# A two-batch transformer kernel on one core: the first batch's heads are weighed on GpSimd inside the attention, and projected and routed in its last ten steps

## The diff under test

- `split_maxima` moves from VectorE (two operations) to GpSimd (three).
- GpSimd weighs groups 0 to 13 during phases 18 to 30, with powers for reciprocals and roots, and scales the first batch; VectorE weighs the last two groups.
- From step 246 of 256 the first batch is turned, projected, added, normed and sent through the router inside the loop; its slots and its 16 scatters follow at the end of the attention. The second batch comes after that.
- The rows of tokens for the expert tiles are loaded eight tiles ahead instead of four, into eight buffers, by an unrolled loop; a tile's weights are loaded once the up projections that used their buffer are done, not after the product behind them.
- At the start x comes before the identity, cosines and sines come by ScalarE's queue, the first two chunks are projected before the last two are turned, V goes to other banks, and the first group of keys and queries is waited for in halves.
- In the third block the GELU layer is ordered anew, with the second router's work between.

The diff, cut to its core (VectorE's code before for weighing, which the change mostly moves, is left out, as are declarations):

```diff
--- before.py
+++ after.py
...
 OUT_STEP = 3
 EVAC_AT = (1, 0)
 QH = QT // 2
+TURN_AT = STEPS - 10
+PROJECT_AT = TURN_AT + 1
+POS_BANK = ((3, 7), (5, 7))
 AA = (0, 2, 3, 1)
...
 XB = 4
...
             sp.dma_start(X[:, TPC * c:TPC * (c + 1), :],
                          a["x"].rearrange("b (t p) d -> p (b t) d", p=P)[:, TPC * c:TPC * (c + 1), :]).then_inc(in_x[c], 16)
+        load_x(0)
         sp.dma_start(ident[:], a["ident"]).then_inc(in_id, 16)
-        load_x(0)
         for j, n in enumerate(("Wq", "Wk")):
             sp.dma_start(wqkv[:, j, :], a[n]).then_inc(in_w, 16)
-        sp.dma_start(cosT[:], a["cos"]).then_inc(in_tab, 16)
-        sp.dma_start(sinT[:], a["sin"]).then_inc(in_tab, 16)
...
+                                 .rearrange("k g d t -> k (g d) t")).then_inc(kq_loaded[u] if g else half_loaded[aa // 2], 16)
...
-        def load_weights0(b, t):
-            e = sp.value_load(tile_e[0:1, bass.ds(t, 1)], min_val=0, max_val=E0 - 1)
+        def load_weights0(t):
+            e = sp.value_load(tile_e[0:1, t:t + 1], min_val=0, max_val=E0 - 1)
             for y, n in enumerate(("W1a", "W1b")):
-                sp.dma_start(W1[:, b, y, :], a[n][bass.ds(e, 1)].rearrange("e d f -> (e d) f")).then_inc(w1t_loaded[b], 16)
-        def load_tile0(b, t):
-            s = sp.value_load(tile_s[0:1, bass.ds(t, 1)], min_val=0, max_val=R0 + T0 - 1)
-            sp.dma_start(XE0[:, b, :], xslots0.rearrange("(t p) w -> t p w", p=P)[bass.ds(s, 1)]
-                         .rearrange("t p w -> (t p) w")).then_inc(s0_loaded[b], 16)
+                sp.dma_start(W1[:, t % XB, y, :], a[n][bass.ds(e, 1)].rearrange("e d f -> (e d) f"))\
+                    .then_inc(w1t_loaded[t % XB], 16)
...
-        for b in range(XB):
-            load_tile0(b, b)
-        with sp.Fori(0, T0 // XB - 1) as i:
-            for b in range(XB):
-                sp.wait_ge(g0_done, i * XB + (b + 1))
-                load_tile0(b, i * XB + (XB + b))
-                load_weights0(b, i * XB + (XB + b))
-        for t in range(T0 - T0 % XB, T0):
-            sp.wait_ge(g0_done, t - XB + 1)
-            load_tile0(t % XB, t)
-            load_weights0(t % XB, t)
+        for t in range(XD):
+            load_tile0(t)
+        for t in range(XB, T0):
+            sp.wait_ge(ab0_ready, 2 * (t - XB + 1))
+            load_weights0(t)
+            if t + XD - XB < T0:
+                sp.wait_ge(g0_done, t - XB + 1)
+                load_tile0(t + XD - XB)
...
-                           empty[:, 0:RW].unsqueeze(1).to_broadcast([P, n, RW])).then_inc(y0_scattered[b], 16)
+        def split_maxima(p):
+            pool.wait_ge(sm_taken, UNITS * (p + 1))
+            if p >= 2:
+                pool.wait_ge(st_ready, ST_AT["shift", p - 2, 0, 0] + 1)
+            t = TM[p % 2]
+            pool.tensor_scalar(t[:, :, :, MAXROW], mx[p % 2][:], -1.0, None, ALU.mult).then_inc(m_hi, 1)
+            pool.wait_ge(m_hi, 3 * p + 1)
+            pool.tensor_tensor(mlow[:], mx[p % 2][:], t[:, :, :, MAXROW], ALU.add).then_inc(m_hi, 1)
+            pool.wait_ge(m_hi, 3 * p + 2)
+            pool.tensor_scalar(t[:, :, :, MAXROW + 1], mlow[:], -1.0, None, ALU.mult).then_inc(m_hi, 1)
+            pool.wait_ge(m_hi, 3 * p + 3)
+            pool.sem_inc(tm_ready, 1)
...
                             dst[:, :], bass.IndirectOffsetOnAxis(ap=idx[:, t, k:k + 1].bitcast(U32), axis=0),
                             XI[:, t, k, :], None, bounds_check=slots - 1, oob_is_err=False).then_inc(scattered, 16)
+        for p in range(2):
+            split_maxima(p)
+        flat = orows.rearrange("r d -> (r d)").rearrange("(p c) -> p c", p=P)
+        for b in range(EB):
+            w = 2 * N // EB
+            pool.dma_start(flat[:, w * b:w * (b + 1)], zeros).then_inc(y_scattered[b], 16)
+        for b in range(XB):
+            lo, hi = R0 + T0 * b // XB, R0 + T0 * (b + 1) // XB
+            n = hi - lo
+            pool.dma_start(xslots0.rearrange("(t p) w -> p t w", p=P)[:, lo:hi, :],
+                           empty[:, 0:RW].unsqueeze(1).to_broadcast([P, n, RW])).then_inc(y0_scattered[b], 16)
+        chain = Chain(pool, pool_step)
+        def norm_view(lo, hi):
+            return NRM.rearrange("p (q m d) -> p q m d", q=QT, d=8)[:, :, 4 * lo:4 * hi, :]
+        def weights_of_heads(lo, hi):
+            pool.wait_ge(st_taken, ST_AT["out", 2 * hi - 1, 0, 0] + 1)
+            n = 4 * (hi - lo)
+            o = OT[:, :, lo:hi, :, :].rearrange("p q g a v -> p q (g a) v")
+            rv = rden[:].rearrange("p (q m) -> p q m", q=QT)[:, :, 4 * lo:4 * hi]
+            chain(pool.tensor_tensor(rv, o[:, :, :, 2 * HD], negs[:, 0:1].unsqueeze(2).to_broadcast([P, QT, n]), ALU.pow))
+            r2 = rv.rearrange("p q (m s) -> p q m s", s=2)[:, :, :, 1]
+            chain(pool.tensor_scalar(r2, r2, lams[:, 4:5], None, ALU.mult))
+        def weigh_heads(lo, hi):
+            n = 4 * (hi - lo)
+            o = OT[:, :, lo:hi, :, :].rearrange("p q g a v -> p q (g a) v")
+            rv = rden[:].rearrange("p (q m) -> p q m", q=QT)[:, :, 4 * lo:4 * hi]
+            nr = norm_view(lo, hi)
+            chain(pool.tensor_tensor(nr, o[:, :, :, 0:2 * HD], rv.unsqueeze(3).to_broadcast([P, QT, n, 8]), ALU.mult))
+            n2 = nr.rearrange("p q (m s) d -> p q m s d", s=2)
+            A = TMP[:].rearrange("p (q m d) -> p q m d", q=QT, d=8)[:, :, 2 * lo:2 * hi, :]
+            chain(pool.tensor_tensor(A, n2[:, :, :, 0, :], n2[:, :, :, 1, :], ALU.add))
+            sq, half = n2[:, :, :, 0, :], n2[:, :, :, 1, :]
+            chain(pool.tensor_tensor(sq, A, A, ALU.mult))
+            chain(pool.tensor_tensor(half[:, :, :, 0:4], sq[:, :, :, 0:4], sq[:, :, :, 4:8], ALU.add))
+            chain(pool.tensor_tensor(half[:, :, :, 4:6], half[:, :, :, 0:2], half[:, :, :, 2:4], ALU.add))
+            dst = ssq[:].rearrange("p (q m) -> p q m", q=QT)[:, :, 2 * lo:2 * hi]
+            chain(pool.tensor_tensor(dst, half[:, :, :, 4], half[:, :, :, 5], ALU.add))
+        def scales_of_heads():
+            chain(pool.tensor_scalar(rms0[:], ssq[:].rearrange("p (q m) -> p q m", q=QT)[:, :, 0:NH],
+                                     1.0 / (2 * HD), EPS, ALU.mult, ALU.add))
+            chain(pool.tensor_tensor(rms0[:], rms0[:], negs[:, 1:2].unsqueeze(2).to_broadcast([P, QT, NH]), ALU.pow))
+        def scale_heads():
+            A = TMP[:].rearrange("p (q b h d) -> p q b h d", b=NB, h=NH, d=8)[:, :, 0]
+            chain(pool.tensor_tensor(A, A, rms0[:].unsqueeze(3).to_broadcast([P, QT, NH, 8]), ALU.mult))
+            pool.sem_inc(tok_ready, 2)
+        for p in range(2, PHASES):
+            split_maxima(p)
+            if p == 18:
+                pool.wait_ge(lam_ready, 1)
+                pool.wait_ge(rows_stored, 24 * 16)
+                weights_of_heads(0, 8)
+            if p == 19:
+                weigh_heads(0, 4)
+            if p == 20:
+                weigh_heads(4, 8)
+            if p == 21:
+                scales_of_heads()
+            if p == 22:
+                scale_heads()
+            if p == 26:
+                weights_of_heads(8, 12)
+            if p == 27:
+                weigh_heads(8, 12)
+            if p == 30:
+                weights_of_heads(12, 14)
+                weigh_heads(12, 14)
+                pool.sem_inc(heads_weighed, 1)
+        for c in range(2):
+            t = slice(TPC * c, TPC * (c + 1))
+            pool.wait_ge(var_ready, c + 1)
+            pool.tensor_scalar(std[:, 0, t], mv[:, t, 1], EPS, None, ALU.add)
+            chain(pool.tensor_scalar(std[:, 1, t], mv[:, t, 1], 1.0 + EPS_FFN, EPS_FFN * EPS, ALU.mult, ALU.add))
+            pool.tensor_tensor(rstd[:, :, t], std[:, :, t], negs[:, 1:2].unsqueeze(2).to_broadcast([P, 2, TPC]), ALU.pow)\
+                .then_inc(std_ready, 1)
+        for c in range(2):
+            t = slice(TPC * c, TPC * (c + 1))
+            pool.wait_ge(tok_ready, c + 3)
+            for k in range(2):
+                ins = pool.tensor_copy(XI[:, t, k, 0:P], XS[:, t, :])
+            ins.then_inc(xi0_ready, 1)
...
-        for j in range(2 * NC):
+        def project_qk(j):
             c, w = divmod(j, 2)
+            pe.wait_ge(xT_copied, NC if j > 4 else c + 1)
             if j >= 4:
                 pe.wait_ge(qk_taken, j - 3)
             for y in range(2):
                 ins = pe.matmul(BK[2 * (j % 4) + y], wq2[:, 2 * w + y, :], XT[:, C * c:C * (c + 1)],
                                 start=True, stop=True)
             ins.then_inc(qk_ready, 1)
-        pe.wait_ge(in_wo, 32)
-        for c in range(NC):
-            pe.wait_ge(qk_taken, 2 * NC)
+        def project_v(c):
             for k in range(TPC):
                 t = TPC * c + k
-                ins = pe.matmul(BK[4 + c][:, P * k:P * (k + 1)], XT[:, P * t:P * (t + 1)], wqkv[:, 2, :],
+                ins = pe.matmul(BK[c][:, P * k:P * (k + 1)], XT[:, P * t:P * (t + 1)], wqkv[:, 2, :],
                                 start=True, stop=True)
```

(244 more changed lines are left out.)

179 lines of the change are left out of this document (66 added, 113 removed).

## What the kernel has to compute

```python
q = rope(x @ Wq), k = rope(x @ Wk)             # 2H = 32 maps of depth 4
probs = softmax(q k^T * scaling)               # float32, b x 32 x 1024 x 1024
w = probs[:, :, 0] - lam * probs[:, :, 1]
attn = w @ v                                   # 16 heads x 8
attn = attn * rsqrt(mean(attn**2) + EPS) * subln_g * (1 - LAMBDA_INIT)
x = layernorm(x + attn @ Wo)

xn = x * rsqrt(mean(x*x) + eps) * ln_w
vals, idx = top_k(xn @ Wg + bg, 2)             # 8 experts of width 512
out = sum_e w_e * ((silu(xn @ W1a_e + b1a_e) * (xn @ W1b_e + b1b_e)) @ W2_e + b2_e)
x = layernorm(x + out)

x = layernorm(x + conv_pooled_attention_gelu(x))
vals, idx = top_k(softmax(x @ router_w + router_b), 2)   # 16 experts of width 176
x = layernorm(x + shared_mlp(x) + routed_mlps(x))
```

## Baseline

| | us |
|---|---|
| time, median of 3 runs | 1185.06 |
| lowest and highest | 1181.86, 1187.63 |
| the profiled execution | 1180.17 |
| its span | 1178.3 |
| TensorE busy | 1001.4 (85%) |
| VectorE busy | 914.1 (78%) |
| ScalarE busy | 769.4 (65%) |
| GpSimd busy | 205.5 (17%) |

### Its profile

How to read it: one execution, slowest core, us unless ns; L and a number is a source line. 1 busy time by engine, 2 the same in 40 slices (tenths; PEclk the granted TensorE clock), 3 DMA queues, 4 the chain that set the end, 5 groups by cost and what they waited for, 6 DMA issues and landing times.

```text
span 1178.3 us, 23143 instructions
## 1 busy us (share of the span) xinstructions
PE 1001.4 (85%) x8512; PEld 464.6 (39%) x8544; DVE 914.1 (78%) x1433; ACT 769.4 (65%) x1524; POOL 205.5 (17%) x207
## 2 busy tenths in 40 slices
PE   6599999999999999999999995369998466868990
PEld 3212222222222222222222224268897444635660
DVE  6889999999999999999999976726665686553335
ACT  2249999999999999999999994223333643431333
POOL 8210000000000000000000000642333230173662
PEclk9669999999999999999999997569999696878995
DMA  4498960000000000000000003146665200012423
GB/s 124 138 237 214 159 101 15 1 15 14 16 1 15 15 15 1 15 14 12 5 15 2 1 1 90 43 122 209 203 202 153 86 23 1 6 39 51 131 73 107
DMA packets 83469, 79.08 MB, mean 67 GB/s; under 512 B 10122, under 2 KB 66847, under 8 KB 83367
## 3 DMA queue, kind: packets, MB, share of 16 engines
q1 hardware_dynamic: 77271, 65.97, 22.3%
q0 software_dynamic: 6096, 11.71, 3.3%
HBM read 46.99 MB, written 33.04 MB: 68 GB/s over the span
## 4 chain that ended last, share of the span: by engine, by line
PE 58%; DVE 11%; ACT 10%; issue 8%; SPq 7%; POOL 3%; DMA 3%; POOLq 0%; ACTq 0%; DVEq 0%
PE PVp L744 21%; PE ST L733 19%; ACT E L1111 8%; PE SM L1025 3%; SPq L469 3%; POOL xslots L585 2%; PE SM L691 2%; DVE mx L1414 2%; PE ST L1035 2%; PE ST L718 2%; SPq L472 2%; SPq L467 1%; PE ST L905 1%; SPq L473 1%; DVE XS L1495 1%
## 5 line engine op out<-in xcount | busy, mean ns | idle before, releaser
L1414 DVE TENSOR_REDUCE mx<-SM 128x1 f32<-128x1024 f32 x512 | 591.9, 1216 | 41.2 <-PE SM L691 41.2
L1111 ACT ACTIVATE E<-ST 128x512 f32<-128x512 f32 x1024 | 552.9, 601 | 52.6 <-PE ST L733 40.8
L691 PE MATMUL SM<-KG,QG 64*128 64x512 bf16 x1024 | 332.5, 392 | 6.1 <-DVE mx L1414 3.7
L733 PE MATMUL ST<-Q,KG 64*128 64x512 bf16 x1024 | 324.9, 385 | 6.0 <-ACT E L1111 5.3
L744 PE MATMUL PVp<-E,Vw 128*32 128x256 f32 x4096 | 321.9, 392 | 0.4 <-ACT E L1111 0.4
L585 POOL DMA_INDIRECT xslots<-XI,idx x64 | 63.7, 996 | 758.5 <-DVE idx L1567 739.1
L733 PEld LDWEIGHTS ST<-Q,KG 64*128 64x128 bf16 x1024 | 67.8, 93 | 232.9 <-ACT E L1111 196.6
L744 PEld LDWEIGHTS PVp<-E,Vw 128*32 128x32 f32 x4096 | 84.5, 108 | 190.0 <-ACT E L1111 175.0
L691 PEld LDWEIGHTS SM<-KG,QG 64*128 64x128 bf16 x1024 | 65.4, 94 | 38.5 <-DVE mx L1414 38.0
L872 PE MATMUL SM<-XT,W 128*128 128x128 f32 x624 | 77.4, 278 | 0.0
L872 PEld LDWEIGHTS SM<-XT,W 128*128 128x128 f32 x624 | 73.9, 194 | 0.0
(11 more groups left out here) (304 smaller groups left out, 975.6 us busy)
## 6 DMA issues: line engine op xcount, KB each, us to landing
W<-in_W1a SPq DMA_DIRECT2D x39, 256.0 KB
W<-in_W1b SPq DMA_DIRECT2D x39, 256.0 KB
xslots<-XS SPq DMA_DIRECT2D x4, 2064.0 KB, 34.7
xslots<-XS SPq DMA_DIRECT2D x1, 3096.0 KB, 14.3
QG<-qrows SPq DMA_DIRECT2D x64, 48.0 KB
KG<-krows SPq DMA_DIRECT2D x64, 48.0 KB
XE<-xslots SPq DMA_DIRECT2D x39, 64.5 KB, 2.4
VF<-xslots SPq DMA_DIRECT2D x16, 129.0 KB, 2.4
```

Source lines behind the costliest of these rows:

```text
L691: ins = pe.matmul(SM[n % 2][:, C * h:C * (h + 1)], QG[g % GB][r, P * qt:P * (qt + 1)], KG[g % GB][r, aa % 2, C * h:C * (h + 1)], start=Tru ...
L733: pe.matmul(bank[:], KG[g % GB][r, aa % 2, P * k:P * (k + 1)], Q2[p % 2][r, :], start=True, stop=True).then_inc(st_ready, 1)
L1111: act.activation(E[s % NE][:, aa, :], ST[n % 3][:], ACT.Exp).then_inc(st_taken, 1)
L1414: dve.reduce_max(mx[p % 2][:, m // 4, aa:aa + 1], SM[n % 2][:], AX).then_inc(sm_taken, 1)
```

## A guess before measuring

It took TensorE, busy 588.6 of 600 us, to bound the attention, with the sure gain behind it. Gains of 17 + 4 + 4 + 6 less 3 made 28 us, so 1157 us, range 1142 to 1178.

## Measured

Change in run time: -0.81%.

| | before | changed |
|---|---|---|
| median, us | 1184.53 (6 runs) | 1174.89 (6 runs) |
| lowest and highest | 1181.86, 1187.63 | 1171.52, 1177.52 |
| the profiled execution | 1180.17 | 1177.48 |
| its span | 1178.3 | 1175.7 |

The changed kernel is faster by 0.8%: the ratio is 0.9919, with a 95% interval of 0.9896 to 0.9942. That is 9.6 us by the medians.

A forecast was written before the change was run, and what follows sets the result against it.

The forecast's parts named there:

- The step that failed: In the attention: GpSimd, idle in all 600 us, takes the weighing of fourteen of sixteen head groups if no split comes late.
- The rival named: In the attention: GpSimd's later splits and slowed maxima cost 1.3 us a phase, 42 us, giving 1199 us; slower had 0.08.
- at most the few microseconds: In the attention: moving the two splits per phase to GpSimd gains at most TensorE's few microseconds of waiting for a maximum.
- First batch routed early: Behind the attention: the first batch's 16 transfers (20 us) run beside the second's projection and routing, gaining about 17 us.
- the estimate of 743 us: Behind the attention: the second batch has its slots at 743 us, and 20 us more of transfers give 764.
- Work put into the last ten steps: End of the attention: TensorE has room without maxima, but its waits in program order may cost 2 to 3 us.
- Start: First scores: waiting for two chunks of x and half a group of keys makes them about 4 us earlier than 45.45.
- Expert tiles: The 39 expert tiles, TensorE busy 26.7 of 30 us: earlier slots and weights give about 4 us.
- Conv block and second router: Second router: the last down projection, done before the choice for the first batch, brings about 6 us.

## Review

### Why the prediction was wrong: a long operation that was given no cost

The forecast was 1157 us, a gain of 28; measured were 1174.9 us, a gain of 9.6, ratio 0.9919 (0.9896 to 0.9942).

Three words are used below. A phase is one of the 32 equal parts of the attention. A split is the small step at the end of each phase that turns its maxima into two bfloat16 rows, and TensorE needs it soon after; the change moved it from VectorE to GpSimd. A power is GpSimd's element-by-element `ALU.pow`, which stands for the reciprocals and roots when the heads are weighed.

**The main cause.** A power on GpSimd costs about 0.16 us an element of a partition: 41.28 us for 256, 20.8 for 128, 10.6 for 64. The change put powers of 256, 128 and 128 elements into GpSimd's program ahead of the split that each phase of 19.6 us needs, and TensorE stood until the split came. The splits around the powers came after 43.4, 22.4 and 22.7 us instead of 19.6, some 27 us in all with what the next phases made up or lost. In the longest of these waits, 22.5 us, TensorE's granted clock fell as well, from 1.00 to 0.50, and its first 4.7 us of work after it ran at that half clock; this is in the 27 us.

Cut into pieces of 64 elements, one a phase, the same powers cost nothing that shows. That kernel took 1135.7 us where the one before took 1177.3, ratio 0.9656 (0.9633 to 0.9679), against 0.9905 (0.9877 to 0.9932) for the changed kernel on a chip of almost the same speed. The difference is 2.5%, or 29 us. Two other kernels differ only in the size and place of the powers and ran on one chip, both with GpSimd's writes of zeros put ahead of its splits: 1161.8 us with the long powers and 1133.6 us with the small ones, 28.2 us apart.

**The step that failed** was the sentence that GpSimd "is idle in all 600 us, and its new work, fourteen of sixteen groups of heads, fits if no split comes late". The condition was the right one, but the weighing got no term in the sum, and nothing said how long its operations last. Three splits did come late. The trace before held no power, so its price was open, and an open price belonged into the range and the rival. By the sum the idle time was indeed enough: the powers last 93 us of the 600. What an engine must have free is not the sum but each gap between two operations that others wait for.

The Trainium skill, *GPSIMD Engine Reference*, "Elementwise — side-by-side cycle accounting", gives about 2.6 cycles an element for `tensor_tensor`, which has two inputs, and 4497 ns for an addition of 2048 elements. Half of that, 2.25 us, is an estimate for 1024, and the product of 1024 took 1.96 us here, which is near. The figure does not carry over to powers, which took some 80 times as long an element as that product.

**The rival named was wrong as well.** It said that GpSimd's three small operations would end later than VectorE's two in each phase, at 1.3 us a phase, and that its long ones would slow the maxima; no row stood behind the 1.3 us. The three operations do last longer, 1.05 us against 0.47. Yet the splits on GpSimd made a phase shorter, 19.61 us instead of 19.95, as VectorE no longer stops for them between its maxima. With the powers left long, the splits put back on VectorE and GpSimd's writes of zeros early, the kernel took 1147.3 us and its phases were 19.95 us again. That is 13.7 us slower than the kernel with small powers, splits on GpSimd and the same early writes (1133.6 us), and 14.5 us faster than the one with long powers, splits on GpSimd and early writes (1161.8 us). Nor did the long power slow the maxima: three of them took 3.48 us beside it, as with GpSimd idle. The forecast of "at most the few microseconds" for the moved splits was too low: 0.34 us over 31 phases is 10.5 us.

**A second loss was not foreseen.** In the profile taken, TensorE stood 13.6 us for the fourth group of keys, and the phase lasted 36.3 us. The load is held in SyncE's queue by four writes of zeros. The changed kernel starts GpSimd's own writes at 83 us instead of 58, behind two splits, so that they run beside SyncE's, and it comes to the phase that needs the keys 7.4 us sooner. In the kernels that issued GpSimd's writes at 56 to 58 us, the one before among them, SyncE's four took 41 to 45 us; where GpSimd's were issued at 83 to 86 us and SyncE's at about the same time, 60 to 69 us. With GpSimd's issued at 85 us and SyncE's only at 116 us, they took 41.3 us.

This loss hangs on the run: with SyncE's four writes at 69.2 us it was 16.7, with 61.8 us on another chip 1.4. With the 1.4 us the changed kernel still gained only 12.0 us of the 28, so this loss is not the main cause. How much it took of the 9.6 us first measured is not known, as one execution of them was profiled. Loading the group ahead of the zeros made that phase 19.62 us and the time 3.4 us shorter than the changed kernel's on the same chip (1160.6 and 1164.0 us). Writing GpSimd's zeros ahead of its splits made the phase 19.62 us too; that kernel (ratio 0.9867) was not run beside the changed one. Why the same bytes took 61.8 or 69.2 us in one and the same kernel stays open.

**The other terms**, by the two profiles:

- First batch routed early: forecast 17 us, measured 20.6 from the end of the attention to the first tile's load. Sixteen transfers ran during the second batch's routing, as said. The second batch had its slots 26 us after the attention, where the estimate of 743 us meant 31.
- Work put into the last ten steps: forecast 2 to 3 us lost, measured 5.9. TensorE's turns and products of the first batch stand between its scores there, and ScalarE idles 0.9 to 2.2 us in several of the steps.
- Start: forecast 4, measured 4.9.
- Expert tiles: forecast 4, measured 10.8. TensorE was busy for 114.4 of 125.1 us before and for 111.3 of 114.1 after. How much is the slots' and how much the weights' earlier load was not tried apart.
- Conv block and second router: forecast 6, measured 5.8.

So these terms came to 36 us net of the last ten steps, where 28 were forecast. The attention, which was forecast at about 0, cost 33.5 us before its last split in the profiled run. The powers (27 us) and the late keys (16.7 us) took it, and the shorter phases (10.5 us) gave some back.

### What to carry to other kernels

An idle engine can take work only in pieces that fit between two operations that others wait for: compare the longest single operation with the shortest gap, not the sum with the idle time. An operation that no row has a price for is to be priced first, or its cost belongs into the range. And when a small operation on the critical loop moves to the same engine as bulk work, the bulk work must be cut to pieces. Here a gain of 1% became one of 3.4%, most of it by that cut.

### What the runs showed of the hardware

- A power on GpSimd took 1.67 us for 8 elements of a partition, 10.6 for 64, 20.8 for 128 and 41.3 for 256. That is close to a straight line, by an estimate from these four 0.4 us and 0.16 us an element. A product of 1024 took 1.97 us. VectorE's reciprocal of 256 took 1.75 us.
- VectorE's maxima, which read PSUM, ran at 3.48 us for three beside a 41 us power of GpSimd and 3.47 beside its products. VectorE's two small operations on SBUF took 0.20 and 0.23 us beside the power too. Beside two short operations of GpSimd, a product and a sum, they took 1.02 and 0.79, and each ended less than 0.1 us after the GpSimd operation that it met. The Trainium skill, *GPSIMD Engine Reference*, "Specifications", says that GpSimd shares its SBUF interfaces with VectorE, with contention where VectorE has two SBUF inputs or a 2-port mode. The runs agree in part: the maxima, with their one input from PSUM, were spared, and the second small operation, with two inputs from SBUF, was held by the sum, but not by the power. Whether the first, with one input, was in such a mode, no run shows.
- SyncE's queue with large writes in it held the small loads behind them: 41 to 69 us of issues for four writes of 2 MB, and then 12 to 13.5 us for one load's issue.
- TensorE's granted clock was 1.00 before a wait of 22.5 us and 0.50 in the 4.7 us after it. At that level a matmul of 512 columns took 0.60 to 0.63 us instead of 0.38.
